# The score masks as 64 by 64 tiles on TensorE

**Trace summary.** How to read it: one execution, slowest core, us unless ns; L and a number is a source line. 1 busy time by engine, 2 the same in 40 slices (tenths; PEclk the granted TensorE clock), 3 DMA queues, 4 the chain that set the end, 5 groups by cost and what they waited for, 6 DMA issues and landing times.

```text
span 161.8 us, 5166 instructions
## 1 busy us (share of the span) xinstructions
PE 145.7 (90%) x2188; PEld 89.8 (55%) x2188; DVE 89.7 (55%) x154; ACT 91.6 (57%) x175; POOL 40.5 (25%) x77
## 2 busy tenths in 40 slices
PE   6989999898968889999899898998999999999870
PEld 2457887565745557666466475565676555423110
DVE  0064746779686877676775667665734131325341
ACT  3046566551941786947557376567486676774500
POOL 8962667615537530202002010020020000000000
PEclk9999999999999999999999999999999999999997
DMA  3999666975500003407025043000000000001111
GB/s 107 310 312 301 245 163 224 212 179 153 132 0 10 0 8 82 122 17 175 20 61 138 8 109 90 8 0 6 6 0 10 4 0 4 0 0 65 65 65 65
DMA packets 15350, 14.06 MB, mean 87 GB/s; under 512 B 1248, under 2 KB 13024, under 8 KB 15200
## 3 DMA queue, kind: packets, MB, share of 16 engines
q1 hardware_dynamic: 14896, 12.75, 28.2%
q10 hardware_dynamic: 432, 0.99, 1.8%
HBM read 6.26 MB, written 1.05 MB: 45 GB/s over the span
## 4 chain that ended last, share of the span: by engine, by line
PE 75%; DVE 13%; DMA 3%; POOL 2%; issue 2%; ACT 2%; SPq 0%; POOLq 0%
PE bank L851 11%; PE pair L758 11%; PE pair L748 7%; PE bank L758 5%; DVE mx L524 5%; PE pair L645 5%; PE bank L664 4%; DVE mx L533 3%; PE pair L936 3%; PE bank L957 3%; PE bank L673 3%; PE bank L679 3%; PE bank L947 3%; PE bank L655 2%; PE bank L748 2%; PE pair L890 2%
## 5 line engine op out<-in xcount | busy, mean ns | idle before, releaser
L418 ACT ACTIVATE PB<-bank 128x512 f32<-128x512 f32 x80 | 44.6, 597 | 22.4 <-PE bank L758 22.2
L758 PE MATMUL pair<-stack 62*64 62x64 bf16 (+3 forms) x512 | 29.4, 237 | 0.0
L758 PE MATMUL bank<-stack 64*64 64x64 bf16 (+3 forms) x512 | 29.4, 237 | 0.0
L748 PE MATMUL pair<-cb 64*128 64x128 bf16 (+1 forms) x96 | 18.4, 242 | 7.6 <-DVE mx L535 3.2
L851 PE MATMUL bank<-PB,vaug 128*32 128x64 f32 (+3 forms) x512 | 24.0, 305 | 0.0
L528 DVE TENSOR_REDUCE mx<-pair 128x4 f32<-128x1024 f32 x16 | 19.6, 1223 | 6.6 <-PE pair L758 6.6
L758 PEld LDWEIGHTS pair<-stack 62*64 62x64 bf16 x512 | 16.4, 105 | 7.8
L533 DVE TENSOR_REDUCE mx<-pair 128x4 f32<-128x768 f32 x16 | 15.3, 956 | 8.6 <-PE pair L758 8.6
L748 PE MATMUL bank<-cb 64*128 64x128 bf16 (+1 forms) x96 | 18.8, 242 | 0.1
L758 PEld LDWEIGHTS bank<-stack 64*64 64x64 bf16 x512 | 16.2, 105 | 0.9
L325 POOL TENSOR_TENSOR mt<-mx,pa 128x64 f32<-128x64 f32 x8 | 2.5, 315 | 55.5 <-DVE mx L535 55.4
(11 more groups left out here) (87 smaller groups left out, 219.1 us busy)
## 6 DMA issues: line engine op xcount, KB each, us to landing
stack<-parts SPq DMA_DIRECT2D x48, 128.0 KB, 2.9
wexp<-in_wexp_dram SPq DMA_DIRECT2D x7, 386.5 KB, 5.4
out_dram<-Y SPq DMA_DIRECT2D x4, 256.0 KB, 2.5
xT<-in_xT_dram ACTq DMA_DIRECT2D x2, 256.0 KB, 4.3
stack<-in_qc_dram SPq DMA_DIRECT2D x4, 128.0 KB, 3.4
stack<-in_kc_dram SPq DMA_DIRECT2D x4, 128.0 KB, 3.4
xT<-in_xT_dram SPq DMA_DIRECT2D x1, 512.0 KB, 6.3
pf<-in_pf_dram SPq DMA_DIRECT2D x1, 455.0 KB, 5.6
```

What stands on the lines that cost most here:

```text
L418: nc.scalar.activation(PB[kind][1 - k][:, :], T_ps[n % 3], ACT.Exp).then_inc(t_taken, 1)
L748: nc.tensor.matmul(out, C("twice", rows), tri.rearrange("p (n s) -> p n s", n=1).broadcast_to([64, 2 * blocks, 64]), start=(n == 0), stop= ...
L758: return nc.tensor.matmul(ps[64 * c:64 * c + 64, at:at + 64 * w], s[rows, head, x, 64 * block:64 * block + 64], s[rows, head, 1 - x, seen] ...
```

**Old kernel.**

| what | value |
|---|---|
| median of 3 runs | 163.81 us (163.65 to 164.46) |
| time of the profiled execution | 163.6 us |
| its span in the trace | 161.8 us |
| TensorE (PE) busy | 145.7 us, 90% |
| TensorE weight loads (PEld) busy | 89.8 us, 55% |
| VectorE (DVE) busy | 89.7 us, 55% |
| ScalarE (ACT) busy | 91.6 us, 57% |
| mask matmuls, line 748 | 96 into `pair` (242 ns mean), 96 into `bank` (242 ns mean) |
| score matmuls, line 758 | 512 into `pair` (237 ns mean), 512 into `bank` (237 ns mean) |

**Computes.**

```python
def alibi_bidirectional_bias(num_heads, seq_len, dtype=jnp.float32):
    half = num_heads // 2
    base = 24.0 ** (1.0 / half)
    slopes = (1.0 / base ** jnp.arange(1, half + 1, dtype=dtype))[:, None, None]
    pos = jnp.arange(seq_len)
    rel = (pos[None, :] - pos[:, None]).astype(dtype)
    neg = jnp.full((seq_len, seq_len), NEG_INF, dtype=dtype)
    fwd = slopes * jnp.tril(rel) + jnp.triu(neg, 1)
    bwd = slopes * jnp.triu(-rel) + jnp.tril(neg, -1)
    return jnp.concatenate([fwd, bwd], axis=0)
...
scores = jnp.einsum('bhqd,bhkd->bhqk', q, k) * (1.0 / np.sqrt(hd)) + bias[None]
attn = jax.nn.softmax(scores, axis=-1)
out = jnp.einsum('bhqk,bhkd->bhqd', attn, v)
out = out.transpose(0, 2, 1, 3).reshape(B, S, D)
return out @ Wf + bf
...
x = x + attention(expert_layer(x, cond_8))
x = x + ffn(low_rank_adapted_linear(x, cond_8))
```

**Modification.** The mask of each half unit is written by two matmuls instead of one, each with 64 of the 128 columns of "twice" as weights and 64 of the 128 partitions of PSUM as output. There are 384 mask matmuls and 384 weight loads for them instead of 192 and 192; each moves as many columns as before. The scores and the order of all else stay.

```diff
             def mask(side, ps, kind, a):
                 rows = slice(64 * a, 64 * a + ROWS)
                 for n, (h, at, every, blocks) in enumerate(diagonals(side, kind)):
                     tri = C("up" if (side == "S") == (h == 0) else "lo", rows)
-                    out = ps.rearrange("p (n s) -> p n s", s=every)[:, at // every:at // every + 2,
-                                                                    at % every:at % every + 64 * blocks]
-                    nc.tensor.matmul(out, C("twice", rows),
-                                     tri.rearrange("p (n s) -> p n s", n=1).broadcast_to([64, 2 * blocks, 64]),
-                                     start=(n == 0), stop=False, skip_group_check=True)
+                    for c in range(2):
+                        out = ps[64 * c:64 * c + 64, :].rearrange("p (n s) -> p n s", s=every)[
+                            :, at // every:at // every + 2, at % every:at % every + 64 * blocks]
+                        nc.tensor.matmul(out, C("twice", rows)[:, 64 * c:64 * c + 64],
+                                         tri.rearrange("p (n s) -> p n s", n=1).broadcast_to([64, 2 * blocks, 64]),
+                                         start=(n == 0), stop=False, skip_group_check=True)
```

**Forecast.** TensorE was taken to set the pace where the masks run (busy 19.16 of 20 us). Saving 6.8 us in 31 both-units plus about half of 1.3 us in units alone gave 7.5 us less: 156.3 us, within 152.5 to 161.5.

**After the run.** Faster: a run takes 6.4% less time than it did.

The changed kernel takes 153.14 us (152.73 to 154.80, 4 runs) against 163.81 us before: a ratio of 0.936, with an interval of 0.929 to 0.944, 10.7 us less.

A forecast was written before the change was run, and what follows sets the result against it.

The forecast's parts named there:

- the gaps around the masks: At changes of tile shape: an extra 0.07 to 0.08 us per border, array emptying and weights loading in the open.
- a start of accumulation: Opposing reading: the gap at the masks belongs to the accumulation's start, not the shape; 166.3 us, slower by over 0.5% 0.07.
- The strongest way to the other side: Gap not from shape; 192 added matmuls with loads cost the sequencer 0.02 us each: 166.3 us; slower by over 0.5% 0.07.
- The term that was too small: Three borders inside each both-unit, 0.07 + 0.07 + 0.08 = 0.22 us; over 31 both-units 6.8 us less.
- the price of a border: Mask to scores 0.21 us, scores to mask 0.22 us, against 0.14 us between two scores: 0.07 to 0.08 us extra.
- The units that run alone: 18 units with one border each, 1.3 us, about half on the path; early S units sit in a stage with other limits.
- the room that the prediction gave it: Where the masks run, VectorE, busy 14.01 of 20 us, was said to have room for the 7.5 us gain.

**Why the prediction was right, and which term was too small.**

The main cause: the 64 by 128 masks stood between 64 by 64 scores, and each change of TensorE's tile shape, called a border here, stopped the whole array. With masks of the scores' shape a both-unit (one of 31 that compute S scores, for the row maxima, beside T scores, for the exp) fell from 1.13 to 0.73 us, and the kernel from 163.81 to 153.14 us. What shows that it is the shape: a single 64 by 128 matmul of 16 columns of zeros, put between masks and scores in each half of those 31 units of the changed kernel, took it from 153.14 to 165.93 us, while two of 64 by 64 in the same place left it at 153.57 us; the difference is 0.10 us for each change of shape. The Trainium skill, TensorEngine Tiling (Array Packing), section Key Properties, states that changing the tiling mode, not just the tile, drains the engine. The traces agree: the 64 by 128 zeros started 0.23 us after the masks, once those of 256 columns on the other half of the rows had run, and the 64 by 64 zeros 0.07 us after the masks, beside them.

The direction and the mechanism. The prediction read the gaps around the masks as the array emptying and the weights loaded in the open, and not as a cost of the masks' columns or of a start of accumulation. That was right as to the shape. Grouping the uncut masks ahead of the scores, which takes two of the three borders out of each unit and changes no matmul, took the kernel to 157.98 us; the same grouping of cut masks gained nothing (153.61 us), so the order has no gain of its own. Cutting only the S masks, which leaves every border and adds one between S and T mask, made it slower than before, 170.03 us, and its unit 1.36 us. A start of accumulation is not the cause either: the 64 by 128 zeros start none and brought the gap back, and the cut masks start twice as many accumulations as the uncut ones, and with them it went. How a border divides between emptying and weight load no run shows. The loads for the scores do begin 0.21 us after the masks before the change, and 0.02 us after them now.

The cost of the added instructions. The strongest way to the other side put 0.02 us, a price that no row gave, on each of 192 added matmuls. The zeros of the same shape put it at 0.003 to 0.006 us, so they hardly count.

The size. The prediction took 156.3 us as likeliest; 153.14 us was measured, inside the range but 3.2 us lower. The term that was too small is 0.22 us for each of the 31 both-units, 6.8 us in all. From first mask to the product with V a unit lost 0.40 us, and five of them in the steady stretch, with what stands between them, lost 1.86 us (from 11.13 to 9.27 us), 0.37 us each. The step that failed is the price of a border, taken as its gap from start to start, 0.21 or 0.22 us, less 0.14 us, the distance of two score matmuls of 256 columns in one quadrant (one of the four 64 by 64 tiles). That yardstick was itself read right behind a border. In the changed kernel two such scores start 0.11 us apart (70.37 and 70.48), and by that a border costs 0.10 to 0.11 us, not 0.07 to 0.08. The runs agree: with the masks grouped ahead of the scores a unit took 0.84 us with uncut masks, which leave one border inside, and 0.73 us with cut ones, which leave none: 0.11 us for a border, 0.33 us for three.

The other 0.07 us of a unit is an estimate. A border stops all four quadrants at once, so each waits for the longest work in any: the S scores, behind a mask of 128 columns, started 0.21 us after it because the T mask beside it had 256, and now they start after 0.08 us. For the same reason the two halves of a unit did not overlap at all; now the second half's T masks start 0.30 us after the first's, not 0.57 us. Grouping the uncut masks fits the same size: it lets the halves overlap too, and took 0.29 us off a unit for two borders, 0.07 us more than twice 0.11. No run isolates it.

The units that run alone, nine S units ahead of the both-units and nine T units behind them. The prediction gave their one border 0.07 us each and counted half of them, 0.65 us. An S unit alone fell by 0.10 us (0.57 to 0.47 us), and so did most T units (0.56 to 0.46 us, or 0.50 to 0.40 us). The first both-unit begins 0.55 us earlier after nine S units, and the stage of the nine T units fell from 16.32 to 15.40 us, 0.92 us: together 1.5 us.

What was given back. By the 0.37 us of the steady stretch 31 units would give 11.5 us, with the units alone 13.0 us, but the span at full clock fell by 11 us. The first three both-units won nothing: TensorE's wait there for VectorE's reduction grew from 0.68 to 1.29 us, a second of 0.30 us is new, and the wait ahead of the transposed maxima grew from 0.54 to 0.89 us. The fourth both-unit starts only 0.26 us earlier than before (58.65 to 58.39 us; the last microsecond of it ran at a lower clock), though the first had started 0.55 us earlier. VectorE was busy for all 3.00 us from 54 to 57 us of the span, so the room that the prediction gave it was not there at that point; later VectorE and ScalarE had it. This explains some 1.4 of the 2 us; the rest stays open. The prediction had no term for it, and its miss here offsets part of its miss on the border: that the time came out as near as 3.2 us is in part luck.

**What to carry to other kernels.**

Small matmuls that share TensorE should share a tile shape: what cost here is the border between shapes, 0.10 to 0.11 us each and more where quadrants were unevenly loaded, not the number of matmuls. Such a cost is the gap at a border less what the same matmuls take far from one, not less what they take just behind it. Where shapes can't agree, group those of one shape; uncut masks grouped ahead of the scores brought more than half of the gain (6.0 of 10.7 us). Half a conversion can be worse than none, as with the S masks alone (170.03 us). Such a border is found in a timeline where matmuls of all quadrants start at one instant, at the same distance after short and long work.

**What was not expected of the hardware.**

TensorE's clock was lower for a while in some executions. These are stretches of the profiled execution of the changed kernel, with the columns as above (clock as a share of full speed is the third number from the end):

```profile
54.00:57.00 3.00, 1.47 (x74) 1.39 (x76) 3.00 (x4) 1.98 (x5) 2.86 (x4) 1.00 0.03 5
57.00:60.00 3.00, 2.11 (x60) 1.68 (x54) 1.72 (x4) 2.15 (x5) 0.80 (x3) 0.54 0.01 3
60.00:63.00 3.00, 3.00 (x56) 1.84 (x48) 2.01 (x3) 1.62 (x3) 0.00 (x0) 0.50 0.04 11
63.00:66.00 3.00, 3.00 (x95) 2.52 (x92) 1.95 (x4) 1.62 (x4) 0.19 (x1) 0.82 0.64 154
```

The kernel before, from 54 to 57 us:

```profile
54.00:57.00 3.00, 2.32 (x61) 1.65 (x65) 2.78 (x5) 2.06 (x5) 2.59 (x3) 1.00 0.02 5
```

TensorE, which waited for VectorE, was busy 1.47 of the 3 us before its clock fell to 0.50, the 1.2 GHz level; in the kernel before it was busy 2.32 us of the same three and kept 1.00. This execution took 154.80 us (mean clock 0.977), one at 0.983 took 153.47 us, and the two at 1.000 took 152.73 and 152.81 us: 2 us hang on it. That the thinner work brings the lower clock was not tried, and the other runs do not settle it. With the 64 by 64 zeros, and with cut masks grouped, TensorE was busy 1.67 and 1.63 us of the same three and kept 1.00 in the profiled executions. The kernel before had such executions too, 164.98 us at 0.981 and 169.11 us at 0.959 among the fourteen executions timed beside the experiments. With uncut masks grouped the clock was at 0.50 from 52 to 54 us, ahead of the first both-unit. So a lower clock cost the changed kernel up to 2 us in some of its executions, and whether the change makes it likelier is not shown.
